# Node-number and edge scatters moved out of a sort, and three closing stages of a graph layer put into one

## The chip, the cores and the metric

The kernel runs on one core of one Trainium2 chip. The metric is the time of one execution on the device, in microseconds. The core has five engines that take instructions from queues of their own and meet only at semaphores: PE (TensorE, with its weight loads shown apart as PEld), DVE (VectorE), ACT (ScalarE), POOL (GpSimd) and SP (SyncE, which here only issues DMAs).

## The reference, cut to what matters

3125 nodes with 256 features go through two layers, each a graph attention over 50,000 edges and a mixture of experts. The places that the change touches are the norm, the typed product at the end of layer 1's attention, and the input of layer 1's gate, a second graph attention over 32,768 edges (`edge_index`) on columns that are one thin product of the normed rows:

```python
# layer 1, attention: agg is the sum over a node's edges, divided by denom
agg = jax.ops.segment_sum(alpha[..., None] * msg_edge, col_idx, num_segments=n)
out = _typed_matmul(agg.reshape(n, OUT_DIM), a_linears, node_type)   # one of 4 matrices per node
out = jax.nn.sigmoid(skip)[node_type][:, None] * out
...
# layer 1, gate: on the normed rows
h = (x_flat @ W_gat).reshape(M, HEADS, NUM_EXPERTS)                  # 256 -> 16 columns
src = jnp.concatenate([edge_index[0], loops])
dst = jnp.concatenate([edge_index[1], loops])
a_src = (h * att_src).sum(-1)
a_dst = (h * att_dst).sum(-1)
e = jax.nn.leaky_relu(a_src[src] + a_dst[dst], negative_slope=0.2)
...
for ei in range(NUM_EXPERTS):
    hh = jax.nn.gelu(x @ W1[ei] + b1[ei], approximate=False)
    out = out + g[..., None] * (hh @ W2[ei] + b2[ei])
```

## The kernel before, in words

Nodes are padded to 3200 and lie in SBUF as 25 tiles (`NT`) of 128 rows, `k.x`. The program is a row of stages. Each is a block in which every engine has its own instruction list; at its end each engine drains (line 88), the semaphores are cleared (line 90), and all engines meet in a barrier (line 91). The stages: `structure`, `sort_edges`, `ln_scales`, `project0`, `edge_attention`, `finish0`, `ln_scales`, `route`, `dispatch`, `experts_by_tile`, `project1`, `edge_attention`, `finish1`, `ln_scales`, `columns`, `gate_edges`, `gate_scores`, `top2_gates`, `combine`.

**The sort.** `sort_edges` computes for each of the gate's 32,768 edges its place when sorted by target node. The edges are 256 columns of 128 (`GT`); a turn of the loop treats 8 columns (`BT`), so there are 32 turns (`NB`). In a turn SP has loaded a block of 1024 low target numbers, the same for all 128 partitions, from `low_d` into one of two buffers `row` (line 450); it may load block n once `lot` of turn n - 2 is done. VectorE makes `lot` from it (line 615), PE counts matches, ScalarE copies sums out, VectorE picks the places and writes `gplace` (lines 655 to 662). In turn 16 ScalarE's queue writes 7424 single numbers to `xs_d` (`xs_d<-spare`).

The pairs of an edge go to their places in `sort_d` by scatters: an indirect DMA of GpSimd writes one 8-byte pair per partition, so a column takes one scatter, 256 in all. Only `gate_edges`, far behind, reads `sort_d`. GpSimd issues the first two of each 8 columns within `sort_edges` (line 474), 64 in all; the other 192 (`REST`) are cut by the table `SCAT` into pieces that later stages issue through `scatter_edges` (line 717) or in their own lists: 56 in `project0`, 40 in `finish0`, 56 in `experts_by_tile`, 28 in `project1`, 12 in `finish1`. From turn 4 on GpSimd also scatters, a tile of nodes per turn, the nodes' own numbers (4 bytes each) to their slots by type, in `nid_d` (line 480); `project1`'s side reads them much later.

**`project0`** makes tile after tile of queries, keys and values; keys and values go through five buffers `stage` to `kv_d` (line 804, 256 KB a tile), and VectorE waits for the store of a buffer before it writes it again.

**The end of layer 1.** `finish1`: VectorE scales the sums (`hn`, line 2315), PE turns the tile (line 2361), VectorE masks the turned rows by the node's type, four times (`xm`, line 2325), PE multiplies with the four matrices (eight products of 256 columns, line 2375), VectorE adds to `k.x` (line 2339) and takes the row statistics (line 724). `ln_scales` makes mean and reciprocal deviation of all tiles at once. `columns`: VectorE norms (line 1408), PE turns (line 1468), ScalarE copies out in two halves (line 1453), VectorE copies once more, into `xnt`, the turned rows that `gate_edges` needs (line 1414), PE makes 16 columns (line 1481), VectorE keeps them in `router` (line 1425). First and last five tiles of both loops are written out, the three groups between run in a hardware loop.

Of the kernel before, what the change touches and what calls it, by code (L numbers as in the profile page):

```python
# [13 lines left out]
P = 128  # L14
N, D = 3125, 256
NT = 25
# [16 lines left out]
BT = 8  # L33
EARLY = 2
REST = [t for t in range(GT) if t % BT >= EARLY]
SCAT = (56, 96, 152, 180)
# [118 lines left out]
def graph_tables(k, ctx):  # L155
# [13 lines left out]
    k.of_type = k.sb(ctx, "of_type", [1, 32], I32)  # L169

# [186 lines left out]
def sort_edges(k):  # L357
# [9 lines left out]
    with ExitStack() as c:  # L367
# [34 lines left out]
        ids1 = k.sb(c, "ids1", [P, NT], I32)  # L402
        tslot_i = k.sb(c, "tslot_i", [P, NT], I32)
# [28 lines left out]
        s_sorted = k.sem("edges_sorted")  # L432
        s_nt, s_typ, s_tcnt, s_tslot, s_trash, s_ids, s_idd = [k.sem(x) for x in
            ("types_in", "types_chosen", "types_counted", "type_slots", "trash_stored", "ids_ready", "ids_put")]
        with k.block() as block:
# [19 lines left out]
            def _(g):  # L455
# [12 lines left out]
                g.iota(ids1[:, :], [[P, NT]], base=0, channel_multiplier=1).then_inc(s_ids, 1)  # L468
                g.wait_ge(s_ids, 1)
                g.wait_ge(s_trash, 16)  # L470
                for n in range(NB):
                    g.wait_ge(s_place, 2 * n + 2)
                    for t in range(n * BT, n * BT + EARLY):
                        g.indirect_dma_start(k.sort_d, bass.IndirectOffsetOnAxis(k.gplace[:, t:t + 1], 0), k.gpair[:, t, :],
                                             None, bounds_check=GE - 1, oob_is_err=True).then_inc(s_sorted, 16)
                    t = n - 4
                    if t == 0:
                        g.wait_ge(s_tslot, 1)
                    if 0 <= t < NT:
                        g.indirect_dma_start(k.nid_d, bass.IndirectOffsetOnAxis(tslot_i[:, t:t + 1], 0), ids1[:, t:t + 1],  # L480
                                             None, bounds_check=(XT1 + 1) * P - 1, oob_is_err=True).then_inc(s_idd, 16)
                g.wait_ge(s_idd, 16 * NT)
                g.wait_ge(s_sorted, 16 * EARLY * NB)
# [72 lines left out]
            def _(a):  # L556
# [29 lines left out]
                a.wait_ge(s_bared, 64)  # L586

            @block.vector
            def _(e):
# [74 lines left out]
                def type_slots():  # L664
# [19 lines left out]
                    done(e.tensor_copy(tslot_i[:, :], tplace[:, :]))  # L684
# [22 lines left out]
                e.wait_ge(s_place, 2 * NB)  # L707


def scatter_edges(k, block, lo, hi):  # L710

    s_sorted = k.sem("edges_sorted")

# [58 lines left out]
def held(j):  # L772


    return 0 if j == 0 else 1
# [2174 lines left out]
```

## Time and profile before

| | us |
|---|---|
| median of 3 timed runs | 3108.98 (3103.79 to 3111.94) |
| profiled execution | 3101.85 |
| its span | 3100.1 |
| `sort_edges`, first to next stage | 58.8 to 263.8 |
| `project0`, first to next stage | 267.2 to 351.3 |
| `finish1`, first row | 2366.8 |
| `ln_scales` behind it | 2477.7 |
| `columns` | 2481.1 |
| `gate_edges`, first row | 2517.8 |

Times in the rows are counted from the start of the span. An engine is called busy while it works on an instruction; waiting, branches and the issue of DMAs don't count. A name such as `PE pL L545` behind an arrow is the work that the engine waited for. Rows with `q` behind the engine are those of its sequencer.

### The profile page before, as it was taken

To read this page: it belongs to the slowest core of one execution; us is meant where nothing else is said; L and a number is where in the kernel's file an instruction comes from. 1 tells how busy PE (TensorE), PEld (TensorE's weight loads), DVE (VectorE), ACT (ScalarE), POOL (GpSimd) and SP (SyncE) were. 2 spreads that over 40 slices of the span, in tenths; PEclk is the share of its full clock that TensorE was granted. 3 is DMA by queue.
4 is the path that set the end of the run, shared out by engine and by line. 5 is a ranking of instruction groups with operands and counts; after the bars stand their busy time and mean duration, and the time that the engine had idled before them with its cause. 6 is when DMAs were issued, how large, how long until landed. Compare 5 with 4: busy or idle time off the path is not lost. (4 is left out here: it accounts for less than half of the span.)

```text
span 3100.1 us, 41110 instructions
## 1 busy us (share of the span) xinstructions
PE 2243.0 (72%) x11566; PEld 1740.6 (56%) x11566; DVE 1909.0 (62%) x3913; ACT 1227.7 (40%) x3169; POOL 1756.7 (57%) x1695
## 2 busy tenths in 40 slices
PE   1566788888887615994799488888887979999200
PEld 0454466766665513773455366666665779999200
DVE  7733499999998621333455499999997631111538
ACT  0231265656564312442455356566652023333102
POOL 1275677777774343442454577777772037777333
PEclk9987888898988657997899698989988969999655
DMA  4772578888883223224577877887872022222213
GB/s 117 211 61 50 172 248 257 242 256 245 256 242 99 88 76 120 66 66 145 211 307 304 277 238 245 244 244 243 253 233 73 0 53 73 46 60 46 83 45 143
DMA packets 252604, 498.88 MB, mean 161 GB/s; under 512 B 70978, under 2 KB 137020, under 8 KB 248020
## 3 DMA queue, kind: packets, MB, share of 16 engines
q0 software_dynamic: 101280, 314.89, 32.7%
q1 hardware_dynamic: 126892, 166.68, 18.5%
q10 hardware_dynamic: 24222, 14.79, 2.0%
q8 instruction: 98, 1.61, 0.2%
q14 instruction: 112, 0.92, 0.1%
HBM read 374.01 MB, written 122.19 MB: 160 GB/s over the span
## 5 line engine op out<-in xcount | busy, mean ns | idle before, releaser
L971 POOL DMA_INDIRECT kv<-kvr_d,step_rel x440 | 473.0, 1075 | 152.8 <-issue 131.7
L971 POOL DMA_INDIRECT kv<-kv_d,step_src x440 | 471.8, 1072 | 145.9 <-issue 132.9
L1080 PE MATMUL pm<-kv,pick 128*128 128x264 f32 (+1 forms) x1760 | 522.8, 448 | 5.5 <-ACT pick L1017 3.6
L1067 PE MATMUL pq<-acc,hot 128*128 x1760 | 453.4, 404 | 46.5 <-ACT hot L1002 37.4
L1067 PEld LDWEIGHTS pq<-acc,hot 128*128 128x128 f32 x1760 | 354.5, 205 | 111.7 <-issue 56.4
L1080 PEld LDWEIGHTS pm<-kv,pick 128*128 128x128 f32 x1760 | 363.7, 217 | 92.7 <-issue 20.7
L1137 DVE TENSOR_TENSOR prod<-pq,kv 128x1024 f32<-128x1024 f32 x220 | 268.7, 1221 | 74.3 <-issue 21.0
L2511 POOL DMA_INDIRECT rs<-gs_d,pair x256 | 259.8, 1015 | 83.6 <-issue 83.6
L1155 DVE TENSOR_TENSOR kv<-kv 128x512 f32<-128x512 f32 x440 | 283.4, 686 | 16.2 <-ACT kv L1049 15.3
L1009 ACT ACTIVATE gap<-iota,step_neg 128x128 f32<-128x128 f32 x880 | 278.3, 389 | 0.0
L1146 DVE TENSOR_REDUCE cs<-prod 128x32 f32<-128x1024 f32 (+1 forms) x220 | 267.0, 1214 | 0.3
L2597 DVE TENSOR_TENSOR y<-py,b2s 128x256 f32<-128x256 f32 x100 | 42.5, 425 | 313.0 <-PE py L2538 298.4
L1164 DVE SCALAR_TENSOR_TENSOR acc<-acc,keep,pm 128x264 f32 (+1 forms) x440 | 212.0, 482 | 20.0 <-DVE acc L1222 12.9
L2572 ACT ACTIVATE ht<-ph,b1s 128x128 f32<-128x128 f32 x400 | 113.9, 368 | 240.2 <-PE ph L2529 235.5
L2529 PEld LDWEIGHTS ph<-xnt,w 128*128 128x128 f32 x1600 | 197.7, 195 | 13.0 <-DMA w<-in_W 7.9
L2529 PE MATMUL ph<-xnt,w 128*128 128x128 f32 x1600 | 198.1, 278 | 7.8 <-DMA w<-in_W 7.8
L2538 PE MATMUL py<-w,ht 128*128 128x256 f32 x800 | 191.0, 382 | 4.5 <-ACT ht L2572 4.5
L996 ACT ACTIVATE hgap<-loc,npcol 128x512 f32<-128x512 f32 x220 | 157.3, 715 | 73.9 <-DMA loc<-loc_d 73.7
L1030 ACT ACTIVATE shrink<-met,chain 8x1 f32<-8x1 f32 (+1 forms) x54 | 15.8, 293 | 396.6 <-DVE met L1194 396.6
L717 POOL DMA_INDIRECT sort_d<-gpair,gplace x108 | 108.1, 1001 | 110.4 <-POOLq L91 78.4
L1017 ACT ACTIVATE pick<-gap,one 128x512 f32<-128x512 f32 x220 | 156.5, 711 | 9.2 <-PE pm L1080 8.8
L1002 ACT ACTIVATE hot<-hgap,one 128x512 f32<-128x512 f32 x220 | 156.2, 710 | 7.1 <-PE pq L1067 6.8
(493 smaller groups left out, 3956.8 us busy)
## 6 DMA issues: line engine op xcount, KB each, us to landing
loc<-loc_d SPq DMA_DIRECT2D x220, 256.0 KB, 4.9
y_d<-y SPq DMA_DIRECT2D x100, 128.0 KB, 1.9
tab<-tab_d SPq DMA_DIRECT2D x336, 32.2 KB
row<-low_d SPq DMA_DIRECT2D x32, 256.0 KB
w<-in_W SPq DMA_DIRECT2D x2, 4096.0 KB
yrest<-y_d SPq DMA_DIRECT2D x3, 2560.0 KB
xs_d<-bare ACTq DMA_DIRECT2D x1, 7482.0 KB
xs<-xs_d SPq DMA_DIRECT2D x56, 129.0 KB, 2.1
```

The source lines that it names most:

```text
L971: g.indirect_dma_start(kv[:, s % (RG * Q), 0:2 * D], None, kv_d, bass.IndirectOffsetOnAxis(idx_all[:, s:s + 1], 0), bounds_check=last_row, ...
L996: a.activation(hgap[:, n % 2, :], loc[:, n % 2, :], ACT.Abs, bias=k.npcol[:, 0:1]).then_inc(s_hgap, 1)
L1009: ins = a.activation(gap[:, m % 2, r, :], k.iota[:, :], ACT.Abs, bias=k.step_neg[:, m * Q + r:m * Q + r + 1])
L1067: ins = pe.matmul(pq[n % 2][:, r * D:(r + 1) * D], hot[:, n % 2, r * P:(r + 1) * P], flat[:, W0:][:, bass.ds(node[0][n % 4 * 2 + r // 2], ...
L1080: ins = pe.matmul(pm[n % 3][:, 0:W], pick[:, m % 2, 2 * i + r, :], kv[:, s, D:D + W], start=(r == 0), stop=(r == 1))
L1137: e.tensor_tensor(prod[:, n % 2, :].rearrange("p (r d) -> p r d", r=Q), pq[n % 2][:, :].rearrange("p (r d) -> p r d", r=Q), kv[:, s:s + Q, ...
L1146: e.tensor_reduce(cs[:, t % 2, :].rearrange("p (h s) -> p s h", s=CS)[:, n % 4 * Q:n % 4 * Q + Q, :], prod[:, n % 2, :].rearrange("p (r h ...
L1155: e.tensor_tensor(v, v, bc(kv[:, s:s + 2, 2 * D:2 * D + heads].unsqueeze(3), (P, 2, heads, D // heads)), ALU.mult).then_inc(s_vm, 1)
L1164: e.scalar_tensor_tensor(to, to, k.keep[:, n:n + 1], pm[n % 3][:, 0:W], ALU.mult, ALU.add).then_inc(s_add, 1)
L2511: g.indirect_dma_start(rs[:, j, :], None, k.gs_d, bass.IndirectOffsetOnAxis(pair[:, j, 1:2], 0), bounds_check=NP - 1, oob_is_err=True).the ...
L2529: ins = pe.matmul(ph[m % 2][:, f * P:(f + 1) * P], w1[:, n % 2, h, f * P:(f + 1) * P], xnt[:, h, t * P:(t + 1) * P], start=(h == 0), stop= ...
L2538: ins = pe.matmul(py[m % 2][:, 0:D], ht[:, m % 2, f, :], w2[:, m // NT % 2, f, :], start=(f == 0), stop=(f == FC - 1))
```

## The change

1. `sort_edges` issues no scatters. The table `SCAT` becomes `(31, 75, 99, 155, 183)` over all 256 columns: 25 scatters of node numbers and 31 of pairs in `project0`, 44 in `finish0`, 24 in `route` (which had none), 56 in `experts_by_tile`, 28 in `project1`, 73 in `finish1`. The slots and numbers of the nodes (`tslot`, `ids`) are kept for that over the stages.
2. `finish1`, `ln_scales` and `columns` are one stage, with every loop written out. Means and variances are made per group of five tiles, the root by ScalarE, and the norm, the turning and the columns of tile t - 7 stand beside the product of tile t (`LAG`).
3. ScalarE lays the turned rows, in one operation a tile, straight into the memory of the attention's sums (`acc`), which tile t - 7 no longer needs; the second copy is gone. `gate_edges` reads them there. For room `m4` there shares the memory of `key4i`.

```diff
-EARLY = 2
-REST = [t for t in range(GT) if t % BT >= EARLY]
-SCAT = (56, 96, 152, 180)
+SCAT = (31, 75, 99, 155, 183)
...
-                for n in range(NB):
-                    g.wait_ge(s_place, 2 * n + 2)
-                    for t in range(n * BT, n * BT + EARLY):
-                        g.indirect_dma_start(k.sort_d, bass.IndirectOffsetOnAxis(k.gplace[:, t:t + 1], 0), k.gpair[:, t, :],
-                                             None, bounds_check=GE - 1, oob_is_err=True).then_inc(s_sorted, 16)
...
-                g.wait_ge(s_idd, 16 * NT)
-                g.wait_ge(s_sorted, 16 * EARLY * NB)
...
+            scatter_edges(k, block, 0, SCAT[0], True)
...
+            scatter_edges(k, block, SCAT[1], SCAT[2])
...
+            scatter_edges(k, block, SCAT[4], GT)
...
             @block.scalar
             def _(a):
                 a.wait_ge(s_w, 32)
                 a.activation(skip[:, :], skip[:, :], ACT.Sigmoid).then_inc(s_sig, 1)
+                for t in range(NT + LAG):
+                    if t < NT and t % GROUP == GROUP - 1:
+                        g = slice(t - GROUP + 1, t + 1)
+                        a.wait_ge(s_var, t // GROUP + 1)
+                        a.activation(k.tmp2[:, g], k.tmp1[:, g], ACT.Sqrt, bias=k.eps[:, 0:1]).then_inc(s_std, 1)
+                    u = t - LAG
+                    if u >= 0:
+                        a.wait_ge(s_ct, u + 1)
+                        a.activation(xnt[:, u, :], pc[u % 2][:, 0:2 * P], ACT.Copy).then_inc(s_xt, 1)
...
+                for t in range(NT + LAG + 1):
+                    if t + 1 < NT:
+                        masks(t + 1)
+                    if t % GROUP == 0 and 0 < t <= NT:
+                        scales(t // GROUP - 1)
+                    if t + 3 < NT:
+                        scaled(t + 3)
+                    if 0 <= t - LAG + 1 < NT:
+                        norm(t - LAG + 1)
+                    if t < NT:
                         e.wait_ge(s_mm, t + 1)
+                        e.tensor_tensor(k.x[:, t, :], k.x[:, t, :], py[t % 2][:, 0:D], ALU.add).then_inc(s_x, 1)
                         e.wait_ge(s_x, t + 1)
                         row_stats(k, e, t, s_bn)
+                        if t % GROUP == GROUP - 1:
+                            variances(t // GROUP)
+                    u = t - LAG - 1
+                    if u >= 0:
+                        e.wait_ge(s_cm, u + 1)
+                        e.tensor_copy(router[:, u, :], pr[u % 2][:, 0:16]).then_inc(s_r, 1)
+                e.wait_ge(s_r, NT)
```

GpSimd's list from the sort's constants to the end of `project0`, before (x and a number is how often the row stands there; lines 474 and 717 scatter pairs, line 480 node numbers):

```order
L467 IOTA trash 128x29
L468 IOTA ids_106 128x25
L474 DMA sort_d<-gpair,gplace 32768x2 x10
L480 DMA nid_d<-ids_106,tslot_i 3712x1
L474 DMA sort_d<-gpair,gplace 32768x2 x2
L480 DMA nid_d<-ids_106,tslot_i 3712x1
...
L474 DMA sort_d<-gpair,gplace 32768x2 x6
L88 UNCONDITIONAL_BRANCH
L90 ISA x2
L714 UNCONDITIONAL_BRANCH
L717 DMA sort_d<-gpair,gplace 32768x2 x56
```

And the same stretch of the change:

```order
L464 IOTA trash 128x29
L86 UNCONDITIONAL_BRANCH
L88 ISA x2
L695 UNCONDITIONAL_BRANCH
L698 IOTA ids 128x25
L701 DMA nid_d<-ids,tslot 3712x1 x25
L704 DMA sort_d<-gpair,gplace 32768x2 x31
```

All 89 scatters have left the sort; the 25 of node numbers stand in a row at the head of `project0`, ahead of 31 of pairs.

VectorE's list for a tile in the middle of `finish1`, before (masks of the next tile, scaled sums three tiles on, `x`, statistics):

```order
L2325 SCALAR_TENSOR_TENSOR xm<-ntype,pt_549 128x256 x4
L2315 ISA
L2315 REGISTER_ALU
L2315 TENSOR_TENSOR hn<-acc,rden 128x256
L2339 ISA
L2339 TENSOR_TENSOR x<-x,py_552 128x256
L724 ISA
L724 BN_STATS stats<-x 128x6
```

And in the merged stage of the change (line 2247 norms, line 2273 keeps the columns):

```order
L2220 SCALAR_TENSOR_TENSOR xm<-ntype,pt_562 128x256 x4
L2211 TENSOR_TENSOR hn<-acc,rden 128x256
L2247 TENSOR_SCALAR xn<-x,mean,rstd 128x256
L2265 TENSOR_TENSOR x<-x,py_565 128x256
L713 BN_STATS stats<-x 128x6
L2273 COPY router<-pr_569 128x16
```

The norm of an earlier tile and the copy of its columns stand among the work of this one. PE's list there, in the change (line 2285 turns the sums, line 2298 the normed rows, line 2307 is the typed product, line 2318 the columns):

```order
L2285 MATMUL pt_562<-ident,hn 128x128 x2
L2298 MATMUL pc_566<-ident,xn 128x128 x2
L2307 MATMUL py_565<-wa,xm 128x256 x8
L2318 MATMUL pr_569<-wr,acc 128x16 x2
L2285 MATMUL pt_563<-ident,hn 128x128 x2
```

Before, lines 2361 and 2375 alone took turns there, and the other two kinds had the stage `columns` to themselves.

## Rows read from the trace of the kernel before

**Rows 1.** Timeline at the sort's end: start us, us, engine, line, op, tiles, idle before, releaser

```profile
252.29 0.98 POOL L474 DMA_INDIRECT sort_d<-gpair,gplace  x1 [0.30 <-issue]
...
263.79 0.20 DVE L741 TENSOR_TENSOR mean<-stats 128x25 f32<-128x25 f32 x1 [15.24 <-PEq L91]
```

**Rows 2.** Drains at block ends (ns min/median/max, start us): sort, project0, finish0

```profile
L88 POOLq DRAIN  x2: 40/3682/7323, 255.6 to 263.7; - x2
L88 DVEq DRAIN  x1: 17/17/17, 248.8 to 248.8; - x1
...
L88 POOLq DRAIN  x1: 4627/4627/4627, 341.3 to 341.3; - x1
L88 SPq DRAIN  x1: 7/7/7, 350.6 to 350.6; - x1
...
L88 POOLq DRAIN  x2: 40/1678/3316, 1043.7 to 1058.5; - x2
L88 DVEq DRAIN  x1: 17/17/17, 1057.8 to 1057.8; - x1
```

**Rows 3.** Instructions by line: scatters of the sort, project0, finish0; then project0's `stage`

```profile
L480 POOL DMA_INDIRECT nid_d<-ids,tslot_i x25: 978/982/1187, 143.2 to 242.8; - x25
...
L717 POOL DMA_INDIRECT sort_d<-gpair,gplace x56: 978/982/1096, 267.9 to 339.0; - x56
...
L717 POOL DMA_INDIRECT sort_d<-gpair,gplace x40: 978/982/1212, 989.6 to 1041.4; - x40
...
L828 DVE TENSOR_TENSOR stage<-pa,bqkv x25: 691/691/693, 274.8 to 347.5; 128x512 f32<-128x512 f32 x25
```

**Rows 4.** Waits from 100 to 256 us: us in total, times, longest us

```profile
DVE lot L615 <- DMA row<-low_d: 58.6, 20, 6.5
```

**Rows 5.** Timeline of VectorE: turns 7, 8, 19, 20 and 31 of the sort

```profile
140.75 0.49 DVE L615 TENSOR_SCALAR lot<-row,pcol 128x1024 bf16<-128x1024 bf16 x1 [0.63 <-PE pL L545]
143.04 0.49 DVE L615 TENSOR_SCALAR lot<-row,pcol 128x1024 bf16<-128x1024 bf16 x1 [0.63 <-PE pL L545]
...
188.27 0.49 DVE L615 TENSOR_SCALAR lot<-row,pcol 128x1024 bf16<-128x1024 bf16 x1 [6.40 <-DMA row<-low_d]
196.41 0.49 DVE L615 TENSOR_SCALAR lot<-row,pcol 128x1024 bf16<-128x1024 bf16 x1 [6.48 <-DMA row<-low_d]
...
243.44 0.62 DVE L615 TENSOR_SCALAR lot<-row,pcol 128x1024 bf16<-128x1024 bf16 x1 [5.09 <-DMA row<-low_d]
```

**Rows 6.** DMA queues (packets, MB, share): 124-143, 200-244, 270-340 us; burst 176-200

```profile
q1 hardware_dynamic: 697, 1.26, 20.0%
...
q1 hardware_dynamic: 1432, 2.61, 72.3%
...
q1 hardware_dynamic: 3025, 5.51, 21.5%
...
q10 hardware_dynamic: 6559, 0.03, 54.0%
```

**Rows 7.** Instructions by line: finish1's `x`, columns' `router`, gate_edges' first

```profile
L2339 DVE TENSOR_TENSOR x<-x,py x25: 420/422/422, 2385.0 to 2475.8; 128x256 f32 x15, 128x256 f32<-128x256 f32 x10
...
L1425 DVE COPY router<-pr x25: 166/168/175, 2485.2 to 2516.7; 128x16 f32 x15, 128x16 f32<-128x16 f32 x10
L2582 DVE TENSOR_TENSOR ag<-router,att x2: 574/576/577, 2517.8 to 2519.0; 128x400 f32<-128x400 f32 x2
```

**Rows 8.** Timeline of a tile in `finish1`: PE's weight loads

```profile
2445.47 0.36 PEld L2361 LDWEIGHTS pt<-ident,hn 128*128 128x128 f32 x2
...
2445.79 3.32 PEld L2375 LDWEIGHTS py<-wa,xm 128*128 128x128 f32 x16
```

**Rows 9.** Busy us of each engine, then clock, DMA share, GB/s: finish1, columns

```profile
2440.00:2460.00 20.00, 19.51 (x96) 16.90 (x95) 13.57 (x39) 0.00 (x0) 0.00 (x0) 1.00 0.00 0
...
2500.00:2517.00 17.00, 15.65 (x76) 14.72 (x74) 9.24 (x38) 5.34 (x24) 0.00 (x0) 0.50 0.00 0
```

**Rows 10.** `route`: its first row, and its `router` copies by line

```profile
1063.37 0.38 SPq L1565 DMA_DIRECT2D wr<-in_Wr  x1
...
L1583 DVE COPY router<-pr x25: 166/167/168, 1068.8 to 1098.1; 128x8 f32<-128x8 f32 x25
```

More of the change, by code:

```diff
@@ L2269, in _, with finish1 @@
                         turned_kv(j + 1)
-def finish1(k, acc):
+def finish1(k, acc, xnt, router, ahead):
     nc, io = k.nc, k.io
     T = 4
+    LAG = GROUP + 2
     with ExitStack() as c:
@@ L2325, in masks @@
                         e.scalar_tensor_tensor(
-                            xm[:, j, n, :, :], bc(ntype[:, bass.ds(t * P, P)].unsqueeze(1), (P, 2, P)), float(n),
-                            pt[j % 2][:, 0:2 * P].rearrange("p (c n) -> p c n", c=2), ALU.is_equal,
-                            ALU.mult).then_inc(s_xm, 1)
-                def turn(i, first, last):
-                    for j in range(GROUP):
-                        t = i * GROUP + j
-                        if not last or j + 1 < GROUP:
-                            masks(t + 1, (j + 1) % GROUP, first and j + 1 < GROUP)
-                        if not last or j + 3 < GROUP:
-                            scaled(t + 3, (j + 3) % GROUP, first and j + 3 < GROUP)
+                            xm[:, t % GROUP, n, :, :], bc(ntype[:, t * P:(t + 1) * P].unsqueeze(1), (P, 2, P)), float(n),
@@ new lines, in _ @@
+                for t in range(3):
+                    scaled(t)
+                e.wait_ge(s_nt, 16)
+                masks(0)
+                for t in range(NT + LAG + 1):
[8 more added lines that the diff above has]
+                    if t < NT:
@@ L2354, in _, with turned @@
                 pe.wait_ge(s_wr, 1)
[L2356 removed]
+                def turned(t):
                     pe.wait_ge(s_hn, t + 1)
[L2358 to L2359 removed]
+                    if t >= 2:
+                        pe.wait_ge(s_xm, (t - 1) * T)
                     for h in range(2):
[L2361 to L2362 removed]
+                        ins = pe.transpose(pt[t % 2][:, h * P:(h + 1) * P], hn[:, t % GROUP, h * P:(h + 1) * P], k.ident[:, :])
@@ L2363, in turned @@
                     ins.then_inc(s_tr, 1)
-                def turn(i, first, last):
-                    for j in range(GROUP):
-                        t = i * GROUP + j
-                        if not last or j + 1 < GROUP:
-                            turned(t + 1, (j + 1) % GROUP, first and j + 1 < GROUP)
+                turned(0)
+                for t in range(NT + LAG + 1):
+                    if t + 1 < NT:
+                        turned(t + 1)
+                    u = t - LAG
+                    if 0 <= u < NT:
+                        pe.wait_ge(s_xn, u + 1)
+                        if u >= 2:
+                            pe.wait_ge(s_xt, u - 1)
+                        for h in range(2):
+                            ins = pe.transpose(pc[u % 2][:, h * P:(h + 1) * P], xn[:, u % GROUP, h * P:(h + 1) * P],
+                                               k.ident[:, :])
+                        ins.then_inc(s_ct, 1)
+                    if t < NT:
@@ L2845, in attention @@
     edge_attention(k, k.acc, (k.step_src, k.step_rel)[layer], (k.kv_d, k.kvr_d[0:NP * 8])[layer], rows, heads)
-    (finish0, finish1)[layer](k, k.acc)
+    if layer == 0:
+        finish0(k, k.acc)
 def mix0(k, ahead):
```

253 lines of the change are left out of this document (86 added, 167 removed).

## The prediction, made before the changed kernel ran

> **What bounds the kernel now.** The profiled run took 3101.85 us, 3100.1 of it span; the median of the timed runs is 3108.98, 7 us more. Every stage closes with a barrier of all engines. So I read each place that the change touches by what reaches its barrier last, and not by busy shares over the whole span.
>
> The first place is the sort, `sort_edges`. GpSimd's last scatter begins at 252.29 us, and no engine works until 263.79 us [rows 1]. GpSimd's drain at the block's end fills the gap: it begins at 255.6 us and takes 7323 ns, where VectorE's, at 248.8 us, takes 17 ns [rows 2]. The other scattering blocks show a law: 56 and 40 scatters are followed by drains of 4627 and 3316 ns [rows 2, 3], 83 ns a scatter; here 64 + 25 = 89 scatters, at 82 ns, make the 7323.
>
> Next, what the loop of the sort waits for. It has 32 turns. VectorE's `lot` of turn n needs block n of the low rows, which SP loads into two buffers, and VectorE waits 58.6 us for these loads, 20 times [rows 4]. Turns 7 and 8 start 2.29 us apart, with PE as the releaser. Turns 19 and 20 are 8.1 us apart, and turn 31 starts at 243.44 us after 5.09 us of waiting for its load [rows 5]. The queue of the loads shows why. From 124 to 143 us, with ten 8-byte scatters beside them, 697 packets take 20.0% of 16 engines: 0.200 x 16 x 19 us / 697 = 87 ns each. From 200 to 244 us it is 0.723 x 16 x 44 / 1432 = 355 ns. In `project0`, with 55 of the same 8-byte scatters beside the stores, it is 0.215 x 16 x 70 / 3025 = 80 ns [rows 6]. What stands beside the slow packets alone is the 4-byte scatter of node numbers to `nid_d`, 25 of them between 143.2 and 242.8 us [rows 3]. ScalarE's burst of 4-byte writes (`xs_d<-spare`) comes on top once; it takes 54% of 24 us, 13 us [rows 6].
>
> The third place is the end of layer 1: `finish1`, `ln_scales`, `columns`. In `finish1` PE is the limit: per tile 0.36 us of weight loads for the turning and 3.32 for the product, 3.68 us [rows 8], where 25 tiles follow each other at (2475.8 - 2385.0) / 24 = 3.78 us, branches of the loop included [rows 7]. In `columns` the tiles are (2516.7 - 2485.2) / 24 = 1.31 us apart [rows 7]. The granted clock is 0.50 there and 1.00 in `finish1` [rows 9], 1.2 and 2.4 GHz. `gate_edges` starts at 2517.8 us [rows 7].
>
> **The sort loses all 89 scatters.**
> - The end: with no scatter, landing and drain to wait for, the block closes with VectorE, at 248.8 us plus 0.8 us of barrier (262.9, the end of the drain, to 263.7 now): 249.6 us. Gain 14 us, nearly certain: ScalarE's landings are of transfers that begin in turn 16 or before.
> - The loop: turn 8 stays at 143.04 us and 23 turns follow. At 2.29 us they take 53 us; I take 2.5, since some turn always waits a little, 57.5 us. The burst stays, and turn 20 now shows 6 us over the pace, so I give it two such turns, 12 us. Turn 31 then starts at 143.0 + 57.5 + 12 = 212.5 us, not 243.4. Gain 31 us. Bounds: 0, if something else slows the loads, and 39 us (2.29 us a turn, 8 us of burst).
> - Together 45 us (14 to 53).
>
> **Where the scatters go.** `project0` has 25 of 4 bytes and then 31 of 8 bytes, again 56. Its GpSimd end stays at 341.3 + 4.6 = 345.9 us, under the block's at 350.6 [rows 2]; count and drain cost nothing. But the `nid_d` scatters now come 1.3 us apart, not 4, with the stores of `kv_d` beside them. In the sort they held the DMA engines for at most 2.9 us each: 101 us from 143 to 244, less 23 loads of 0.7 us (128 packets x 87 ns / 16) and 13 us of burst, over 25. That makes up to 72 us here. If stores take turns with them, 72 + 25 x 0.7 = 90 us stand against 84 us now, and some 10 us are lost; if no store passes before they are through, five `stage` buffers fill and 20 tiles follow at (347.5 - 274.8) / 24 = 3.0 us [rows 3], +52 us. If the cost is small, the buffers hide it, as one landing may be 14 us late. I take +2 us, since in the sort loads still passed in between.
> - `finish0` gets 44 for 40: 4 x 1.29 + 0.3 us moves the end of its drain from 1047.0 to 1052.5 us, under VectorE's 1057.8 [rows 2]. Nothing.
> - `route` gets 24. From about 1064.1 us, 0.7 after the stage's first row [rows 10], 24 x 1.29 = 31 us, 2.1 to land and 2 of drain give 1099.2 us, against a last VectorE row at 1098.1. +1 us; at the slowest scatter of `finish0`, 1212 ns [rows 3] with 0.3 between, +6.
> - The merged stage gets 73: 94 us, and 8 us of landing and drain, near 2470 us. Compute ends 30 us later. Nothing.
>
> The Trainium skill's page "SBUF — State Buffer" (section "SBUF: two separate sides") speaks against scatters beside VectorE: GpSimd can't write descriptors while a VectorE operation holds the port pair that they share. The trace agrees as far as 1212 ns against a median of 982 goes, and with every scatter at that price the merged stage's still end at 2486 us, under cover.
>
> **The merged stage.** Up to the first `x` row at 2385.0 us [rows 7] nothing changes.
> - 24 more tiles at 3.68 us, without branches: 88.3 us (90.8 now).
> - PE's columns work stands beside 17 of the 25 tiles (t = 8 to 24, seven behind). In `columns` its weight loads are busy 14.72 of 17 us [rows 9], 1.13 us a tile at half clock; half of it is 0.57. At `finish1`'s rates it is 0.36 for the two that turn and four of 3.32 / 16 = 0.21: 1.2 us. I take 1.0, nearer to the rows at full clock: 17 us.
> - VectorE needs 13.57 of 20 us in `finish1`, 2.5 us a tile, and 9.24 of 17 us in `columns`, 0.7 a tile [rows 9], with a copy that goes. With a fifth of eight small operations, 0.4 us, that is at most 3.6 us under PE's 4.7. No new limit.
> - The tail: the last five tiles wait for their variances. `x`, statistics, seven operations at 0.2 us, ScalarE's root, the reciprocal and an `xn` are 4.1 us, then six tiles at 1.3 and the last columns at 1.5: 13.5 us. One barrier, 1 us, closes it.
> - 2385.0 + 88.3 + 17 + 13.5 + 1 = 2504.8 us, against 2517.8. Gain 13 us; bounds 20 (0.57 a tile, a tail of 13) and 4 (1.2 a tile, a tail of 19).
> - New waits: ScalarE's copies queue behind its root of each group, which waits for VectorE's variances; the `router` copy holds VectorE's next masks until PE's thin products. Who waits behind both is PE, for masks and turned rows one tile on; the 3.3 us of the running product cover it.
>
> **Sum.** -45 + 2 + 1 - 13 = -55 us. From the median: 3109 - 55 = **3054 us** (3047 from the profiled run).
>
> **Rivals.**
> 1. The sort's loads stay slow, because they read one row for 128 partitions, or for the burst. Against it: 87 ns a packet before 143 us with the same reads. For it: that stretch holds five loads. Only the 14 us are won: 3109 - 14 + 3 - 13 = 3085 us. Chance 0.12.
> 2. The `nid_d` scatters take the slowness into `project0`. Halfway between its two bounds, +31 us for +2: 3083 us. For it: 355 ns a packet. Against it: stores are five deep, loads were two. Chance 0.15. The Trainium skill's "DMA: Bandwidth & Descriptors" (section "Queues, rings and completion order") says that a completion count lands only after every earlier write of that DMA engine, of any queue; by it each `kv_d` store reports behind the 4-byte writes, which is this rival. It would hold beside 8-byte scatters too, where rows 6 show nothing of it.
> 3. PE and VectorE hold each other up in the merged stage, and nothing is won there: 3067 us. Chance 0.08.
> 4. Slower than before: in `project0` no store passes while a scatter blocks for b us. The stage then ends at 268 + 25 b + 63 us instead of 351, and the other 57 us are gone at b = 3.1, just over the bound; at b = 4 it is +80 us, 3132 us. Against it: in the sort loads did pass. Chance 0.04.
>
> **The numbers.** The forecast has 0.61. The range takes in rivals 1 to 3 and the upper bounds of the gains: 3036 to 3086 us. A measurement of this kernel can't tell 0.3%, 9 us, from no change. Faster by more has 0.94, within 0.02, slower 0.04.
>
> **What would show it.** No scatter in the sort, its block closing at 215 to 225 us, `lot` 2.3 to 2.5 us apart outside the burst, packets of its loads near 90 ns. `project0` 84 us long, its drain 4.6 us. `route` closed by GpSimd. The merged stage some 138 us long, tiles 3.7 us and then 4.7 us apart, the clock at 1.00 up to the tail. I am wrong if the sort's loads are late with no scatter beside them, or if VectorE in `project0` waits for a landing of `kv_d`.

## The result and the profile after

The changed kernel took 3024.91 us (3024.69 to 3029.34) beside 3110.46 us (3103.79 to 3113.92) for the kernel before: the ratio is 0.9731, interval 0.9712 to 0.9750. That is a gain of 85.5 us, where 55 were forecast, and the time lies 11 us below the range. Its profiled execution has a span of 3023.0 us, 77.1 less than that of before. By stages, each from barrier to barrier:

| stage | before | after | difference | forecast |
|---|---|---|---|---|
| `sort_edges` | 204.9 | 151.8 | -53.1 | -45 |
| `project0` | 84.1 | 83.5 | -0.6 | +2 |
| `route` | 35.8 | 35.9 | +0.1 | +1 |
| `finish1`, `ln_scales`, `columns` | 150.9 | 130.3 | -20.6 | -13 |
| `edge_attention` of layer 1 | 638.6 | 633.1 | -5.5 | 0 |
| all others together | 1985.8 | 1988.4 | +2.6 | 0 |

**The sort's end.** The first view is that of the block ends (line 86 here; ns min/median/max, then start us): sort, `project0`, `route`, merged stage.

```profile
L86 POOLq DRAIN  x2: 34/545/1056, 60.8 to 209.9; - x2
...
L86 DVEq DRAIN  x1: 17/17/17, 209.1 to 209.1; - x1
...
L86 POOLq DRAIN  x1: 4617/4617/4617, 288.1 to 288.1; - x1
...
L86 SPq DRAIN  x1: 7/7/7, 296.2 to 296.2; - x1
...
L86 POOLq DRAIN  x1: 2013/2013/2013, 1043.4 to 1043.4; - x1
...
L86 DVEq COMPARE_BRANCH  x1: 41/41/41, 1045.7 to 1045.7; - x1
...
L86 POOLq DRAIN  x1: 6012/6012/6012, 2405.0 to 2405.0; - x1
...
L86 DVEq DRAIN  x1: 17/17/17, 2438.4 to 2438.4; - x1
```

Against [rows 2], the sort now closes with VectorE: its drain stands at 209.1 us, and the next block begins at 209.9. GpSimd's long drain of 7.3 us is gone. The law of some 83 ns a scatter holds where the scatters went: 24 in `route` give 2013 ns, 56 in `project0` 4617, 73 in the merged stage 6012 (82). None of them ends last. In `route`, which the prediction had closed by GpSimd, GpSimd is through at 1043.4 + 2.0 = 1045.4 us, 0.3 before VectorE's branch: it was close, but no cost.

**The sort's loop.** The timeline of VectorE, turns 16 to 21 and 31, and of its waits from 100 to 211 us the two on `lot` (us in total, times, longest):

```profile
161.73 0.49 DVE L597 TENSOR_SCALAR lot<-row,pcol 128x1024 bf16<-128x1024 bf16 x1 [0.64 <-PE pL L526]
164.03 0.48 DVE L597 TENSOR_SCALAR lot<-row,pcol 128x1024 bf16<-128x1024 bf16 x1 [0.64 <-PE pL L526]
166.67 0.49 DVE L597 TENSOR_SCALAR lot<-row,pcol 128x1024 bf16<-128x1024 bf16 x1 [0.98 <-DMA row<-low_d]
174.89 0.48 DVE L597 TENSOR_SCALAR lot<-row,pcol 128x1024 bf16<-128x1024 bf16 x1 [6.55 <-DMA row<-low_d]
178.57 0.48 DVE L597 TENSOR_SCALAR lot<-row,pcol 128x1024 bf16<-128x1024 bf16 x1 [2.02 <-DMA row<-low_d]
181.73 0.49 DVE L597 TENSOR_SCALAR lot<-row,pcol 128x1024 bf16<-128x1024 bf16 x1 [1.49 <-PE pL L526]
...
204.74 0.48 DVE L597 TENSOR_SCALAR lot<-row,pcol 128x1024 bf16<-128x1024 bf16 x1 [0.63 <-PE pL L526]
```

```profile
DVE lot L597 <- PE pL L526: 18.3, 24, 1.6
DVE lot L597 <- DMA row<-low_d: 12.1, 5, 6.5
```

Turn 31 starts at 204.74 us, where it was 243.44 [rows 5]. From turn 8 on every turn outside the burst takes 2.30 us and waits for PE alone: from 181.73 to 204.74 us there are ten of them. The burst of 4-byte writes (ScalarE's `xs_d<-spare` of turn 16) takes 17.7 us for four turns (164.03 to 181.73), 8.5 more than four turns at 2.30 (9.2). Waits for the loads fell from 58.6 us [rows 4] to 12.1. From 185 to 207 us the loads' queue had 1152 packets at 29.9%: 0.299 x 16 x 22 / 1152 = 91 ns each, against 355 [rows 6].

**`project0`.** The same queue there, from 222 to 250 us, and the one wait of VectorE for a store of `kv_d`:

```profile
q1 hardware_dynamic: 1373, 2.51, 84.3%
```

```profile
244.15 0.42 DVE L815 TENSOR_TENSOR acc<-pb,bqkv 128x256 f32 x1 [1.81 <-DMA kv_d<-stage]
```

The slow packets did move: 0.843 x 16 x 28 / 1373 = 275 ns each, while the 25 scatters of node numbers run at the stage's head. Yet VectorE waits 1.8 us in all for a store, and the stage is no longer. Such a wait was one of the two signs by which the prediction called itself wrong; it came once, and cost nothing that shows.

**The merged stage.** First the `x` rows of tiles before and after the columns join, then the busy us of each engine (PE, PEld, DVE, ACT, POOL), granted clock, DMA share and GB/s of two stretches:

```profile
2330.46 0.42 DVE L2265 TENSOR_TENSOR x<-x,py 128x256 f32<-128x256 f32 x1 [1.14 <-PE py L2307]
2334.13 0.42 DVE L2265 TENSOR_TENSOR x<-x,py 128x256 f32<-128x256 f32 x1 [1.14 <-PE py L2307]
...
2400.98 0.42 DVE L2265 TENSOR_TENSOR x<-x,py 128x256 f32<-128x256 f32 x1 [1.35 <-PE py L2307]
2405.27 0.42 DVE L2265 TENSOR_TENSOR x<-x,py 128x256 f32<-128x256 f32 x1 [1.35 <-PE py L2307]
```

```profile
2387.00:2407.00 20.00, 19.80 (x114) 17.71 (x113) 14.43 (x48) 1.15 (x3) 12.77 (x13) 1.00 0.02 2
2426.00:2439.00 13.00, 9.50 (x54) 9.08 (x52) 5.81 (x25) 3.14 (x9) 0.00 (x0) 0.68 0.00 0
```

A tile takes 3.67 us without columns and 4.29 with them, so the columns add 0.62 us in a tile of this kind, and 0.70 on the mean of the 17: 25 tiles take 100.0 us from the first `x` row to the last, of which 24 x 3.67 = 88.1 are the product's. PE is busy 19.80 of 20 us at a clock of 1.00 (2.4 GHz), where `columns` had 0.50 (1.2 GHz) [rows 9]; VectorE has 14.43 of 20. The weight loads of one tile's columns and the stage's tail show where time went:

```profile
2422.25 0.63 PEld L2318 LDWEIGHTS pr<-wr,acc 128*128 128x128 f32 x4
...
2426.74 0.42 DVE L2265 TENSOR_TENSOR x<-x,py 128x256 f32<-128x256 f32 x1 [2.79 <-PE py L2307]
...
2429.70 0.41 DVE L2247 TENSOR_SCALAR xn<-x,mean,rstd 128x256 f32<-128x256 f32 x1
2429.76 0.52 PEld L2318 LDWEIGHTS pr<-wr,acc 128*128 128x128 f32 x4 [2.68 <-ACT acc L2196]
...
2433.65 0.98 PEld L2318 LDWEIGHTS pr<-wr,acc 128*128 128x128 f32 x4
...
2437.98 0.17 DVE L2273 COPY router<-pr 128x16 f32<-128x16 f32 x1 [0.68 <-PE pr L2318]
```

The four loads of the columns take 0.63 us beside the products and 0.98 in the tail. The granted clock was 1.00 from 2324.8 to 2430.6 us and 0.50 behind that; PE had stood idle for 2.7 us just before it fell. The last `x` row is at 2426.74 us and the stage ends at 2439.1: 12.4 us of tail.

### The profile page after: what moved, and what is told of

Read it like the earlier page. It is cut to its first block and busy times, and to the rows that moved or that the text cites. A ratio compares the mean times of both kernels' runs of the same rounds, so it can differ in the third digit from the quotient of the medians.

```text
span 3023.0 us, 40765 instructions
## 1 busy us (share of the span) xinstructions
PE 2220.6 (73%) x11566; PEld 1723.2 (57%) x11566; DVE 1904.0 (63%) x3919; ACT 1226.0 (41%) x3148; POOL 1748.0 (58%) x1695
## 3 DMA queue, kind: packets, MB, share of 16 engines
q1 hardware_dynamic: 126892, 166.68, 18.8%
## 5 line engine op out<-in xcount | busy, mean ns | idle before, releaser
L704 POOL DMA_INDIRECT sort_d<-gpair,gplace x172 | 171.0, 994 | 136.7 <-POOLq L89 85.2
L1153 DVE SCALAR_TENSOR_TENSOR acc<-acc,keep,pm 128x264 f32 (+1 forms) x440 | 211.0, 480 | 22.3 <-DVE acc L1211 12.5
L2466 PEld LDWEIGHTS ph<-acc,w 128*128 128x128 f32 x1600 | 196.7, 194 | 13.0 <-DMA w<-in_W 7.9
L2466 PE MATMUL ph<-acc,w 128*128 128x128 f32 x1600 | 197.2, 277 | 7.8 <-DMA w<-in_W 7.8
```

The costliest lines, as they stand in the source:

```text
L1153: e.scalar_tensor_tensor(to, to, k.keep[:, n:n + 1], pm[n % 3][:, 0:W], ALU.mult, ALU.add).then_inc(s_add, 1)
L2466: ins = pe.matmul(ph[m % 2][:, f * P:(f + 1) * P], w1[:, n % 2, h, f * P:(f + 1) * P], xnt[:, t, h * P:(h + 1) * P], start=(h == 0), stop= ...
```

## The experiments

Times are medians beside the kernel before on the same chip, or single times where the text says so; the lengths of stages are from each kernel's trace. I call the 4-byte scatters of node numbers dense when they go to neighbouring words, as in both kernels, and spread when each number lands 64 bytes from the next. A gain "by the ratio" is what the ratio lacks of 1, times the time of before; its bounds are those of the interval.

**Both kernels again, and each half of the change alone.**

> The kernel before, unchanged, for a second profile of it. Theory A: its stages are as long as in the first profile within 1 us each, except the sort, whose waits for loads come and go with the 4-byte scatters; the sort is then 205 to 215 us long and carries most of what the median (3110 us) has over the first profile (3102 us). Rival B: the sort is 205 us again and the difference lies in edge_attention, whose second one was 5.5 us shorter in the changed kernel without any change to it.

One time: 3115.57 us, its sort 214.7 us long. So the sort of before varies: 204.9 in the profile before, 214.7 here, and 225.0 in the profile of `merge_only` below. Its waits for loads rise with it, 58.6 us [rows 4], 65.0 here, and 68.9 in `merge_only`:

```profile
DVE lot L615 <- DMA row<-low_d: 65.0, 20, 12.8
```

```profile
DVE lot L615 <- DMA row<-low_d: 49.8, 12, 12.0
DVE lot L615 <- DMA loc_d<-locr: 19.1, 3, 8.3
```

(The last row names a transfer that was done long before, in `structure`; I count it with the loads.) These sorts are 9.8 and 20.1 us longer: VectorE is through 4.4 and 16.9 us later in the stage, and GpSimd comes to its drain 12.2 and 10.0 us behind it instead of 6.8. Theory A holds for the sort. Its "within 1 us" does not hold for the two `edge_attention`, of which that of layer 0 is 5.8 us longer (643.4 for 637.6) and that of layer 1 2.4 shorter.

> The scatters placed as in the change, the end of layer 1 as three stages as before. Theory A (the stages add up): sort_edges 152 us and not 205, project0 84 us, finish1 still 111 us with 73 scatters under it; 3050 us in all, 60 us faster. Rival B: part of the gain needs both changes, and this alone gives less than 50 us.

The edit is the diff of the change without its second and third part. Measured: 3053.18 us against 3113.54, ratio 0.9799 (0.9768 to 0.9829), 63 us by the ratio (53 to 72). Its sort took 154.5 us, `finish1` 110.2, so theory A holds in place; `project0` took 87.3, 3 us over before's, with three waits for stores of 5.2 us in all.

> The merged stage of the change, the scatters where they were before. Theory A: the stage is 130 us long where the three were 151, the sort is 205 to 215 us as before: 3089 us, 21 us faster. Rival B: the merged stage with only 12 scatters beside it is shorter than 130 us by some us, since 73 scatters hold VectorE up there.

The edit is the reverse: the second and third part of the change alone. Measured: 3098.17 us, ratio 0.9931 (0.9908 to 0.9954), 21.5 us by the ratio (14 to 29). The merged stage is 129.5 us long for 150.9, with 12 scatters as with 73, so rival B fell; its sort took 225.0, in a profile that was the slowest of its five times. By the ratios the halves add up, 63 + 21.5 = 84.5 us of 85.5. By the medians (3113.54 before) they are 60 + 15 = 76 us: they add up within their intervals, and no closer.

> The changed kernel, unchanged, for a second profile. Theory A: sort 152 us within 1 us, 3025 us in all; edge_attention of layer 1 is between 633 and 639 us by chance. Rival B: it is 633 us again in this kernel and 639 us again in the kernel before, so that the change moved it.

One time: 3023.25 us, sort 152.9, merged stage 130.2, `edge_attention` of layer 1 634.1. In the other profiles with both parts of the change it is 633.6 to 639.0 us long, with nothing changed in it; with before's end it is 635.0 to 636.9 in three others, and 638.6 in the profile before. So the 5.5 us of the table compare a long one with the shortest of all, and I don't count them as the change's.

**Which scatters slow the sort.** Three kernels put scatters back into the sort of the changed kernel.

```diff
 # ids_in_sort: the numbers back, nothing else
+                for n in range(NB):
+                    g.wait_ge(s_place, 2 * n + 2)
+                    t = n - 4
...
+                    if 0 <= t < NT:
+                        g.indirect_dma_start(k.nid_d, bass.IndirectOffsetOnAxis(k.tslot[:, t:t + 1], 0), k.ids[:, t:t + 1],
...
-            scatter_edges(k, block, 0, SCAT[0], True)
+            scatter_edges(k, block, 0, SCAT[0])
```

> The changed kernel with its 25 scatters of node numbers (4 bytes per partition, to nid_d) back in the sort at turns 4 to 28, as before; the pairs' scatters stay out of it. Theory A (the 4-byte scatters to neighbouring words hold up the loads of the low rows): the loop is slow again over exactly those turns, turns 20 to 31 about 3.5 to 4.5 us apart with row<-low_d as releaser, the sort 190 to 210 us instead of 152, its block closed by a short GpSimd drain of 25 x 83 ns = 2.1 us; about 3070 us in all. Theory B (the slowness is that of all 89 scatters together, or of the pairs'): the sort stays within 5 us of 154 us and the whole near 3028 us.

Measured: 3072.65 us, ratio 0.9903 (0.9881 to 0.9926) to before, so 45 to 53 us over the changed kernel (0.9731 and 0.9758 on its chips). Sort 193.0 us. Three of its turns, its waits, and the loads' queue from 190 to 229 us:

```profile
200.66 0.49 DVE L608 TENSOR_SCALAR lot<-row,pcol 128x1024 bf16<-128x1024 bf16 x1 [3.74 <-DMA row<-low_d]
204.67 0.49 DVE L608 TENSOR_SCALAR lot<-row,pcol 128x1024 bf16<-128x1024 bf16 x1 [2.35 <-DMA row<-low_d]
210.71 0.49 DVE L608 TENSOR_SCALAR lot<-row,pcol 128x1024 bf16<-128x1024 bf16 x1 [4.37 <-DMA row<-low_d]
```

```profile
DVE lot L608 <- DMA row<-low_d: 49.9, 16, 9.4
```

```profile
q1 hardware_dynamic: 1284, 2.35, 61.9%
```

0.619 x 16 x 39 / 1284 = 301 ns a packet. With 25 scatters instead of 89, most of the slowness is there: theory A. GpSimd's drain is 2.1 us long, as foreseen. One more cost was not foreseen: the last of these scatters begins at 236.1 us, yet GpSimd's drain only at 248.0, so it took more than 10 us to land.

```diff
 # pairs_in_sort: two pairs' scatters a turn back, the numbers stay in project0
+EARLY = 2
+REST = [t for t in range(GT) if t % BT >= EARLY]
-SCAT = (31, 75, 99, 155, 183)
+SCAT = (31, 55, 79, 135, 163)
...
+                    for t in range(n * BT, n * BT + EARLY):
+                        g.indirect_dma_start(k.sort_d, bass.IndirectOffsetOnAxis(k.gplace[:, t:t + 1], 0), k.gpair[:, t, :],
```

> The changed kernel with two scatters of pairs a turn (64, of 8 bytes per partition, to sort_d) back in the sort; the node numbers stay in project0 and later stages have as many fewer pairs. Theory A: the loop keeps its pace of 2.3 us a turn outside the burst of 4-byte stores, if GpSimd can issue two scatters (2 x 1.29 us = 2.6 us) a turn it sets the pace only of itself; behind the last turn stand its last scatters, about 2 us to land and 64 x 83 ns = 5.3 us of drain, so the sort is 152 + 10 to 22 us and the whole about 3040 us. Theory B (the pairs' scatters slow the loads too): turns 3.5 us apart and more, VectorE waiting for row<-low_d in most of them, the sort above 185 us.

Measured: 3044.81 us, ratio 0.9808 (0.9785 to 0.9832). Sort 167.0 us, waits for `row<-low_d` 10.3 us in 3 times, no more than without scatters (12.1 in 5): the 8-byte scatters don't slow the loads. What they cost is 5.3 us of drain, 7.5 us for GpSimd to get through its list behind VectorE's end, and 2.4 us in the loop that I had not expected. Three turns of its timeline with no load late, two of them with the scatter that runs beside `lot`:

```profile
186.39 0.98 POOL L471 DMA_INDIRECT sort_d<-gpair,gplace  x1 [0.30 <-DVE gplace L653]
187.04 0.58 DVE L606 TENSOR_SCALAR lot<-row,pcol 128x1024 bf16<-128x1024 bf16 x1 [0.64 <-PE pL L535]
...
194.12 0.98 POOL L471 DMA_INDIRECT sort_d<-gpair,gplace  x1 [0.30 <-DVE gplace L653]
194.59 0.76 DVE L606 TENSOR_SCALAR lot<-row,pcol 128x1024 bf16<-128x1024 bf16 x1 [0.64 <-PE pL L535]
...
197.17 0.76 DVE L606 TENSOR_SCALAR lot<-row,pcol 128x1024 bf16<-128x1024 bf16 x1 [0.64 <-PE pL L535]
```

`lot` takes 0.76 us for 0.49, and turns are 2.58 us apart for 2.30. In both pairs it ends 1.23 us behind the scatter's start (187.04 + 0.58 and 194.59 + 0.76), whether it began 0.65 or 0.47 us behind it; one that began 0.17 us into a scatter (182.45) took 0.48. So it is held until some 0.74 us into the scatter. Two scatters are 2 x 1.29 = 2.58 us, the new length of a turn: VectorE falls into step with GpSimd.

```diff
 # ids_spread: ids_in_sort, each number 64 bytes from the next
-    k.nid_d = k.dram("nid_d", [(XT1 + 1) * P, 1], I32)
+    k.nid_d = k.dram("nid_d", [(XT1 + 1) * P * 16, 1], I32)
...
-                    done(e.tensor_copy(k.tslot[:, :], tplace[:, :]))
+                    done(e.tensor_scalar(k.tslot[:, :], tplace[:, :], 16.0, None, ALU.mult))
```

> As the kernel with the 25 node-number scatters back in the sort, but each 4-byte number lands in a slot 64 bytes from its neighbour's (nid_d 16 times as large, indices times 16; its reader and the trash store follow). If the slowness comes from many small writes to neighbouring words of the same memory lines, it goes: the sort about 154 to 160 us. If it comes from 4-byte writes as such, wherever they go, the sort is as long as with the dense numbers, 190 to 210 us. The strided read of the numbers in dispatch touches as many packets as before, so dispatch should stay near 92 us in both.

Measured: 3023.99 us, ratio 0.9742 (0.9719 to 0.9765), as fast as the changed kernel, with all 25 scatters in the sort. Sort 154.4 us, `dispatch` 91.5. The waits of `lot`, and the queue from 178 to 200 us (0.399 x 16 x 22 / 1243 = 113 ns):

```profile
DVE lot L608 <- DMA row<-low_d: 10.5, 3, 8.3
```

```profile
q1 hardware_dynamic: 1243, 2.27, 39.9%
```

The same number of 4-byte writes, by the same engine at the same turns, costs 39 us of sort when they go to neighbouring words (193.0 for 154.4) and next to nothing when 64 bytes lie between them: sorts without any scatter take 148.7 to 154.5. That the targets are neighbours is the cause of the slow loads, and not the size of a write. Only the one distance was tried, and with it the whole of `nid_d` grew 16 times: which distance is enough, and whether it is the shared line or the small stretch of memory that matters, is not shown.

**What the count of scatters costs.** The kernel before with the same edit of the addresses and all its 89 scatters in place:

```diff
-    k.nid_d = k.dram("nid_d", [(XT1 + 1) * P, 1], I32)
+    k.nid_d = k.dram("nid_d", [(XT1 + 1) * P * 16, 1], I32)
...
-                    done(e.tensor_copy(tslot_i[:, :], tplace[:, :]))
+                    done(e.tensor_scalar(tslot_i[:, :], tplace[:, :], 16.0, None, ALU.mult))
```

> The kernel before with all its 89 scatters in the sort, only each node number 64 bytes from the next. Theory A: the loads are on time, lot at 2.3 to 2.6 us a turn outside the burst, and VectorE is through by about 210 us. GpSimd is then the last: in the kernel before it stood idle for some 15 us between 176 and 252 us, so that its last scatter comes at 235 to 240 us, and with 3 us of landing and 7.3 us of drain the sort is 187 to 193 us long against 205 to 225; about 3090 us in all. So cheap loads alone are worth 15 us or more, and the rest of the gain needs the scatters out. Theory B: the sort stays above 203 us, as GpSimd's count of scatters set its length already.

Measured: 3088.76 us, ratio 0.9964 (0.9950 to 0.9978), 11 us won. Sort 195.6 us, 3 over theory A's range, as GpSimd's last scatter came 3 us later than foreseen. GpSimd's last scatter, and the drains of the two engines in the sort:

```profile
243.41 0.98 POOL L474 DMA_INDIRECT sort_d<-gpair,gplace  x1 [0.30 <-issue]
```

```profile
L88 DVEq DRAIN  x2: 10/14/17, 215.1 to 256.8; - x2
L88 POOLq DRAIN  x2: 40/3682/7323, 245.8 to 253.9; - x2
```

VectorE is through at 215.1 us, 34 earlier than in [rows 2], and GpSimd issues scatters until 28 us later: three a turn are 3 x 1.29 = 3.87 us, more than a turn of 2.58. So the sort had two limits of nearly one height. By length of the sort: no scatter 148.7 to 154.5 us (seven profiles with the burst), pairs alone 167.0, spread numbers alone 154.4, dense numbers alone 193.0, all 89 spread 195.6, all 89 dense 204.9 to 225.0. Mending one limit alone leaves the other; only taking the scatters out meets both.

**Why `project0` pays so little.** Three kernels, one time each: two with at most two stores under way in place of five, and the numbers dense or spread, and one with five stores and spread numbers.

```diff
 # two_dense; two_spread is the same with nid_d 16 times as large
                     e.wait_ge(s_va, t + 1)
+                    if j >= 2:
+                        e.wait_ge(s_sto[j - 2], 16 if first else i * 16 + 16)
+                    elif not first:
+                        e.wait_ge(s_sto[j + 3], i * 16)
                     e.tensor_tensor(stage[:, j, :], pa[j % 2][:, :], b[:, 256:768], ALU.add).then_inc(s_out, 1)
```

> The changed kernel with at most two stores of kv_d under way in project0 instead of five: VectorE writes stage of tile t only when the store of tile t-2 has landed. The 25 scatters of node numbers still stand at the head of that stage. Theory A (the slowness moved with them and five stage buffers hide it): VectorE now waits for kv_d<-stage while they run; project0 is 95 to 115 us long instead of 83.5. Theory B (stores of kv_d are hardly held up): 84 to 88 us.

Measured: 3040.97 us; `project0` 103.0 us. VectorE waits as foreseen; the first two of the rows below are of its timeline, the last is the stores' issue row from 222 to 250 us (KB each, median us to landing):

```profile
229.35 0.69 DVE L821 TENSOR_TENSOR stage<-pa,bqkv 128x512 f32<-128x512 f32 x1 [4.18 <-DMA kv_d<-stage]
...
259.37 0.69 DVE L821 TENSOR_TENSOR stage<-pa,bqkv 128x512 f32<-128x512 f32 x1 [9.05 <-DMA kv_d<-stage]
```

```profile
kv_d<-stage SPq DMA_DIRECT2D x6, 256.0 KB, 8.7
```

> As the run with two stores under way, but each node number 64 bytes from the next (nid_d 16 times as large). Theory A: without writes to neighbouring words no store is late, project0 is 84 to 88 us long, 10 us or more under the run with dense numbers. Theory B: as long as with dense numbers, as then two stores under way are too few in any case.

Measured: 3024.74 us; `project0` 84.2 us, 18.8 less, and a store lands after 2.1 us. Two buffers are enough without the dense numbers.

> The changed kernel with its five stage buffers and each node number 64 bytes from the next. Theory A: the packets of project0's stores take about 90 ns each instead of 275 over the first 28 us, and yet the stage stays at 83 to 84 us and the whole at 3024 us, since the five buffers hid the slow packets already. Theory B: the stage gets shorter by more than 1.5 us, so that the move of the dense numbers did cost.

Measured: 3019.03 us; `project0` 84.0 us. The queue from 222 to 250 us:

```profile
q1 hardware_dynamic: 1296, 2.36, 22.8%
```

0.228 x 16 x 28 / 1296 = 79 ns a packet for 275, and the stage no shorter. The whole is no faster either: beside before on the same chip (3099.67) it is 0.974, as the changed kernel's 0.9731 and 0.9758. So the five buffers hide the dense numbers, nearly always. Of the seven profiles that have them at the head of `project0`, six show 82.8 to 83.8 us, as before's 82.6 to 84.1, and `sort_only` 87.3 with 5.2 us of waits. The cover is real and thin: with two buffers they cost 19 us.

**A version that may beat both.** The burst of 7424 4-byte writes goes from turn 16 of the sort to SP's list in `finish0`:

```diff
-                    if n == NB // 2:
-                        a.wait_ge(s_xsd, 16)
-                        a.dma_start(k.xs_d.rearrange("(j p) f -> p j f", p=P)[:, :, D:D + 1].bitcast(I32),
-                                    spare[:, :].unsqueeze(2), allow_slow_non_contiguous=True).then_inc(s_xsd, 16)
...
+                sp.dma_start(k.xs_d.rearrange("(j p) f -> p j f", p=P)[:, :, D:D + 1].bitcast(I32),
+                             k.spare[:, :].unsqueeze(2), allow_slow_non_contiguous=True).then_inc(s_spare, 16)
```

> The changed kernel with ScalarE's burst of 4-byte stores (xs_d<-spare) moved from turn 16 of the sort to SP's list in finish0. Theory A: the three late turns (20 us for five turns from 164 to 181.7 us instead of 11.5) fall to the pace of 2.3 us; the sort is 143 to 144 us instead of 152 and the whole about 3015 to 3017 us; finish0 stays at 70 us, since no load of it is late but its weights' (they are issued first). Theory B: the scatters of finish0 (44, on the same DMA engines as the burst) are slowed by it and their drain ends finish0 5 us or more late, so that little is won.

Measured: 3020.14 us (3014.09 to 3023.67), ratio 0.9739 (0.9721 to 0.9758). Sort 141.7 us, `finish0` 69.9. Its waits for loads are nearly gone:

```profile
DVE lot L593 <- DMA row<-low_d: 1.8, 2, 1.1
```

The burst is a second kind of small write that slows loads, and its targets are not neighbours: each number goes to a row of 1032 bytes of its own. In the changed kernel, from 165 to 179 us, 6682 of its writes stand beside these packets of the loads' queue:

```profile
q1 hardware_dynamic: 342, 0.63, 63.9%
```

0.639 x 16 x 14 / 342 = 419 ns a packet. So 64 bytes between the targets clear the loads at 128 writes a turn; 1032 bytes don't at nearly 500 a microsecond.

The median of 3020.14 is only 5 us under the changed kernel's 3024.91 of another chip, and above the 3015 to 3017 foreseen, so both were timed on one chip.

> The kernel with the burst of 4-byte stores in finish0 once more. Sort 141 to 143 us. Theory A: 3012 to 3017 us, 8 to 12 us under the changed kernel on the same chip. Theory B: within 5 us of it, its sort shorter and another stage longer.

> The changed kernel once more, timed beside the one whose burst of 4-byte stores is moved to finish0. Sort 149 to 153 us; 3020 to 3027 us. Theory A (the burst costs the sort 10 us and nothing elsewhere): 8 to 12 us over the other kernel. Theory B (part of it comes back outside the sort): within 5 us of it.

Measured: 3021.88 us (3014.74 to 3023.59) against 3028.15 (3023.39 to 3030.06), with ratios 0.9737 (0.9717 to 0.9756) and 0.9758 (0.9740 to 0.9777) to before. The medians are 6.3 us apart, the means of the five runs 7.9. The sorts are 142.5 and 150.3 us long, 7.8 apart, and `finish0` 69.9 and 70.0. So the burst costs the sort 8 to 10 us and nothing comes back where it went: theory A was right in place. In size the 6.3 us lie between A's 8 and B's 5, and both medians lie above what was foreseen for them (3012 to 3017 and 3020 to 3027). The intervals of the two ratios overlap: the gain over the changed kernel is likely 6 to 8 us, and shown in its stage rather than in the whole.

## Why the prediction was right in places and too small in sum

The direction and the places held, and of the causes those of the sort; the sizes did not. The sum said 55 us and 85.5 came: 30 us are missing. The steps that failed are three: the sort's loop (put at 31 us, it gave 39), the merged stage (put at 13, it gave 20.6), and the base of the sum, a median 7 us above the profile from whose rows every gain was worked out, with no term for the difference (8.4 us). The range missed by the third: it took in both gains at their bounds, 73 us, and of the 12.5 us beyond them 8.4 are the base and 5.5 less 2.6 stages that the change does not touch.

- **The sort's end** (14 us): the mechanism held. The drain and the wait for GpSimd went, and VectorE closes the block 0.8 us before the barrier.
- **The sort's loop** (31 us, bounds 0 to 39): this step was mis-sized, at 39 us and so at its upper bound. I took 2.5 us a turn since "some turn always waits a little"; in the profile none did, all are at 2.30: 23 x 0.2 = 4.6 us. I took 12 us for the burst and it was 8.5. From turn 8 (143.32 us after, 143.04 before) the two make up 8 us. With its one cause gone, the loop went at the pace of the undisturbed turns, and I had that in [rows 5].
- **The cause of the slow loads**: the 4-byte scatters, as I read from their standing alone beside the slow packets. `ids_in_sort` against `pairs_in_sort` shows it. Rival 1, loads slow in themselves, fell. But I did not see that it was the neighbouring words and not the 4 bytes (`ids_spread`), nor that GpSimd's own list was a second limit at almost the same height. That did no harm to the sum, as the change removes both.
- **`project0`** (+2 us): -0.6, and +3 in `sort_only`. The slowness moved as rival 2 said, 275 ns a packet, and the buffers hid it as the forecast said. Rival 2's premise was right and its result wrong. `two_dense` shows what it could have cost, 19 us. (The lower bound of rival 2 held a slip: 90 us against 84 are 6 us lost, not 10.) In `two_dense` stores report after 8.7 us for 2.1 in `two_spread`. By the Trainium skill's page "DMA: Bandwidth & Descriptors" (section "Queues, rings and completion order") a completion count lands only behind every earlier write of its DMA engine, and the 8.7 us would fit that. The runs don't tell it from slow packets: those of `two_dense` take 0.320 x 16 x 28 / 754 = 190 ns on the mean from 222 to 250 us, for 80, and with as many earlier writes in `two_spread` nothing is late.
- **`finish0` and `route`** (0 and +1): 0.4 and 0.1, both under cover.
- **The merged stage** (-13 us, bounds 4 to 20): -20.6, just over the bound, and mis-sized in two terms. The columns were put at 1.0 us a tile between 0.57 and 1.2, near the sum of all six weight loads at full clock. The clock was 1.00, as forecast, but the loads don't add up one by one: the four of the columns take 0.63 us, and the next load begins 0.46 us behind their start. The tile grew by 0.62 to 0.70, and from the first to the last `x` row it is 100.0 us for 105.3. The tail took 12.4 us for 14.5 with the barrier: the chain from the last `x` to the end of the first norm behind it took 3.4 us for 4.1 (2426.74 to 2430.11). Rival 3 fell.
- **The base**: I set the sum off against 3109 and knew that the profiled run was 7 us under it, but gave no reason. The likely reason lies in the stage to be changed: the sort of before is 204.9 us long in that profile and 214.7 and 225.0 in two others, with waits for loads that grow along, while seven sorts without scatters lie within 6 us of each other. So I read the 8.4 us between 85.5 and 77.1 as won on top. This miss was as large as the loop's, and nothing in the sum stood for it. It stays argued: three profiles are few, and `ids_in_sort`, with the slow loads, has four times within 4.2 us, closer than `before_spread` without them (five within 8.7).
- **Chance**: `edge_attention` of layer 1 gave 5.5 us in this pair of profiles; in the others it is 633.6 to 639.0 us with no order in it.

8.1 + 2.6 + 0.9 + 7.6 + 5.5 + 8.4 less 2.6 for the other stages are the missing 30.5 us.

Of the signs that the prediction named, `project0`, the drains, the packets (91 ns), the turns and the clock came as said. The sort's block closed at 209.9 us and not at 215 to 225, the merged stage was 130 us long and not 138, its tiles 4.3 us apart and not 4.7, and `route` was closed by VectorE.

## What to carry to other kernels

When a DMA queue has slow packets, look for small writes beside it. If they go to neighbouring words, try spreading their targets before moving them; it needs only a stride in the address. A burst of thousands has to be moved. Ask of every step in a loop what the next limit is once the first is gone: here GpSimd's scatters and the late loads each held the sort near 194 us. And where the profiled run differs from the median, take a second profile and find the stage that varies: if it is the one that the change mends, reckon with its mean and not with its best case.

## What the runs showed of the hardware that was not expected

- Scatters of 4 bytes per partition to neighbouring words of HBM slow every packet beside them: 301 ns for the packets of loads in `ids_in_sort`, 275 ns for those of stores in `project0`, against 79 to 113 ns with the same scatters 64 bytes apart or with none. The last scatter of this kind in `ids_in_sort` took over 10 us to land.
- GpSimd's drain at a block's end grows with the scatters issued in it, 82 to 84 ns for each: 2.0 us for 24, 4.6 for 56, 6.0 for 73, 7.3 for 89, though all had landed.
- VectorE's `lot`, a bf16 operation with a scalar, takes 0.76 us instead of 0.49 with scatters issued beside it (`pairs_in_sort`, `before_spread`); the `stage` operations of `project0`, with scatters beside most of them, stay at 691 to 693 ns [rows 3]. The Trainium skill's page "SBUF — State Buffer" (section "Who interferes with whom") says that operations of VectorE in a two-port mode and GpSimd's share a port pair under an exclusive lock, so that whoever comes second waits. The prediction had looked for the wait on GpSimd's side alone; here VectorE had it, up to 0.27 us a turn. The rows agree that the second waits, but in a part of the scatter only, from some 0.47 to 0.74 us into its 0.98; that it is this lock is not shown.
- PE's granted clock was 1.00 with the columns' thin products beside the typed ones, whereas `columns` by itself had run at 0.50 [rows 9]: the thin work took the clock of the dense work.
